# A graph attention layer: normalized probabilities with beta on the diagonal, and a GpSimd add into the stream

## What was changed

The exponentials are multiplied by the inverse of their totals while they are still 128 x 128, and beta is added on the diagonal in the same instruction, so that `attend` gives att @ hw + beta * hw in PSUM. VectorE clips that from PSUM into `low`, ScalarE takes the exponential, GpSimd adds the exponential to the stream, and VectorE adds max(pO, 0) from PSUM. The -1 of ELU moves into the bias of the second layer (one small GpSimd instruction). The buffers u and bhw are gone. The order of the steps changes on TensorE, ScalarE and VectorE. The diff is cut to its core, and the bodies of VectorE are written in one line each; after the last group VectorE does the add of the exponential itself.

```diff
# prepare: one constant
+            dve.wait_ge(ident_ready, 1)
+            dve.tensor_scalar(c.beta_ident[:], c.ident[:], c.beta[:], None, ALU.mult).then_inc(beta_ready, 1)
...
# TensorE
             def turn_probs(g):
-                pe.wait_ge(prob_ready, g * GB + GB)
+                pe.wait_ge(scaled, g * GB + GB)
...
             def attend(g, p):
                 pe.wait_ge(probT_ready, g + 1)
                 pe.wait_ge(hw_ready, g * 2 + 2)
-                need(pe, u_ready, g * GB)
+                need(pe, x_ready, g * 2)
...
             def body(g, p):          # after token_rows(g + 1), turn_tokens(g + 2)
+                if exists(g + 1):
+                    scores(g + 1)
                 turn_probs(g)
                 if exists(g + 1):
-                    scores(g + 1)
                     project(g + 1, 1 - p)
...
# ScalarE
             def elu_exp(g):
-                act.wait_ge(low_ready, g + 1)
-                need(act, x_ready, g)
+                act.wait_ge(low_ready, g * 2 + 2)
+                need(act, ex_added, g)
                 act.activation(ex[:], low[:], ACT.Exp).then_inc(ex_ready, 1)
...
             def body(g, p):
                 if exists(g + 1):
                     take_rows(g + 1)
+                if not isinstance(g, int) or g > 0:
+                    elu_exp(g - 1)
                 if exists(g + 2):
                     take_hT(g + 2, p)
                 if exists(g + 1):
                     take_scores(g + 1)
-                if not isinstance(g, int) or g > 0:
-                    elu_exp(g - 1)
                 take_probT(g)
                 if exists(g + 3):
                     norm(g + 3, 1 - p)
                 if exists(g + 1):
+                    probs(g + 1)
                     take_hw(g + 1, 1 - p)
-                    ...
-                    probs(g + 1)
...
# GpSimd
-            def scale_hw(g, p):
-                pool.wait_ge(hw_ready, g * 2 + 2)
-                need(pool, u_ready, (g - 1) * GB)
-                pool.tensor_tensor(bhw[p][:], hw[p][:], bcast(c.beta[:].to_broadcast([128, GB]), D), ALU.mult
-                                   ).then_inc(bhw_ready, 1)
+            def add_exp(g):
+                pool.wait_ge(ex_ready, g + 1)
+                xg = c.x[:, bass.ds(g * GB, GB), :]
+                pool.tensor_tensor(xg, xg, ex[:], ALU.add).then_inc(ex_added, 1)
...
             def body(g, p):
-                if exists(g, G - 2):
-                    pool.wait_ge(u_ready, g * GB + GB)
-                    need(pool, ex_ready, g)
-                    settle(pool, c.settled_pool)
-                    pool.tensor_scalar(low[:], u[:], 0.0, None, ALU.min).then_inc(low_ready, 1)
+                if not isinstance(g, int) or g > 0:
+                    add_exp(g - 1)
                 if exists(g + AHEAD):
                     norm_factors(pool, c, norm_in, g + AHEAD)
-                if exists(g + 1, G - 1):
-                    scale_hw(g + 1, 1 - p)
...
# VectorE
-            def combine(g, p):        # u = pO * rtotal + bhw, four instructions
+            def scale_probs(g):
                 dve.wait_ge(rtotal_ready, g + 1)
                 for b in range(GB):
+                    dve.scalar_tensor_tensor(prob[:, b, :], prob[:, b, :], rtotal[:, b:b + 1], c.beta_ident[:],
+                                             ALU.mult, ALU.add).then_inc(scaled, 1)
             def clip(g):
+                need(dve, ex_ready, g)
+                for k in range(2):
+                    dve.wait_ge(o_ready, g * 2 + k + 1)
+                    dve.tensor_scalar(flat(low[:, 2 * k:2 * k + 2, :]), pO[k][:], 0.0, None, ALU.min
+                                      ).then_inc(low_ready, 1)
-            def elu(g):               # ex = max(u, 0) + ex
             def residual(g):
-                dve.wait_ge(elu_ready, g + 1)
-                xg = flat(c.x[:, bass.ds(g * GB, GB), :])
-                dve.scalar_tensor_tensor(xg, flat(ex[:]), -1.0, xg, ALU.add, ALU.add).then_inc(x_ready, 1)
+                dve.wait_ge(ex_added, g + 1)
+                for k in range(2):
+                    xk = flat(c.x[:, bass.ds(g * GB + 2 * k, 2), :])
+                    dve.scalar_tensor_tensor(xk, pO[k][:], 0.0, xk, ALU.max, ALU.add).then_inc(x_ready, 1)

             def body(g, p):
-                leaky_scores(g + 1); invert_totals(g); mask_scores(g + 1); elu(g - 1); maxima(g + 1)
-                residual(g - 1); combine(g, p); norm_statistics(in, g + AHEAD); norm_statistics(out, g - 1)
-                norm_moments(in, g + AHEAD); norm_moments(out, g - 1)
+                invert_totals(g); scale_probs(g); clip(g - 1); norm_statistics(in, g + AHEAD)
+                leaky_scores(g + 1); mask_scores(g + 1); maxima(g + 1); norm_moments(in, g + AHEAD)
+                residual(g - 1); norm_statistics(out, g - 1); norm_moments(out, g - 1)
```

More of the change, by code:

```diff
@@ L109, in prepare @@
         bank = ctx.enter_context(nc.psum_tensor("prep_bank", [128, 512], F32))
-        adj_landed, w_landed, cleared, ident_ready, transposed, evacuated, mask_half, prod_ready, wa_ready = map(sem, (
+        adj_landed, w_landed, cleared, ident_ready, transposed, evacuated, mask_half, prod_ready, wa_ready, beta_ready = map(sem, (
             'adj_landed', 'w_landed', 'cleared', 'ident_ready', 'transposed', 'evacuated', 'mask_half', 'prod_ready',
-            'wa_ready'))
+            'wa_ready', 'beta_ready'))
         block = ctx.enter_context(nc.Block())
@@ L229, in layer0 @@
         hw = [sb(f"hw{p}", [128, GB, D]) for p in range(2)]
-        bhw = [sb(f"bhw{p}", [128, GB, D]) for p in range(2)]
         leak, e, prob = sb("leak", [128, GB, N]), sb("e", [128, GB, N]), sb("prob", [128, GB, N])
@@ L236, in layer0 @@
         sb("lead_rows", [128, 40])
-        u, low, ex = sb("u", [128, GB, D]), sb("low", [128, GB, D]), sb("ex", [128, GB, D])
+        low, ex = sb("low", [128, GB, D]), sb("ex", [128, GB, D])
         w_raw = {k: sb(f"raw_{k}", [128, C, 2 * D]) for k in ('w3', 'w4', 'w5')}
@@ L255, in layer0 @@
         (straight_landed, gated_landed, biases_landed, sums_ready, turned_ready, gated_hi, gated_lo, straight_hi,
-         straight_lo, biases_ready, last_bhw_ready, bv_wide_ready, bv_out_ready, bias3_ready) = map(sem, (
+         straight_lo, biases_ready, bv_wide_ready, bv_out_ready, bias3_ready) = map(sem, (
             'straight_landed', 'gated_landed', 'biases_landed', 'sums_ready', 'turned_ready', 'gated_hi', 'gated_lo',
-            'straight_hi', 'straight_lo', 'biases_ready', 'last_bhw_ready', 'bv_wide_ready', 'bv_out_ready',
+            'straight_hi', 'straight_lo', 'biases_ready', 'bv_wide_ready', 'bv_out_ready',
             'bias3_ready'))
[L260 to L265, removed]
+        (normed, rows_ready, rows_taken, t_ready, hT_ready, s_ready, w_ready, hw_ready, leak_ready, lrelu_ready, e_ready, top_ready,
+         prob_ready, rtotal_ready, scaled, pt_ready, probT_ready, o_ready, low_ready, ex_ready, ex_added,
+         x_ready) = map(sem, (
+            'normed', 'rows_ready', 'rows_taken', 't_ready', 'hT_ready', 's_ready', 'w_ready', 'hw_ready', 'leak_ready', 'lrelu_ready', 'e_ready',
+            'top_ready', 'prob_ready', 'rtotal_ready', 'scaled', 'pt_ready', 'probT_ready', 'o_ready',
+            'low_ready', 'ex_ready', 'ex_added', 'x_ready'))
         block = ctx.enter_context(nc.Block())
@@ L423, in take_hw @@
                 need(act, o_ready, (g - 1) * 2)
-                need(act, bhw_ready, g - 1)
                 for k in range(2):
@@ L500, in _ @@
             norm(2, 0)
+            probs(0)
             take_hw(0, 0)
-            probs(0)
             over_groups(act, body, peel=4)
@@ L546, in _ @@
                 norm_factors(pool, c, norm_in, g)
-            scale_hw(0, 0)
             over_groups(pool, body, peel=PEEL)
@@ L551, in _ @@
                 pool.tensor_tensor(out[:], b_raw[one][:], b_raw[other][:], ALU.add).then_inc(biases_ready, 1)
+            pool.tensor_scalar(c.bias1[:], c.bias1[:], -1.0, None, ALU.add).then_inc(c.bias1_ready, 1)
             norm_factors(pool, c, norm_out, G - 1)
@@ L573, in invert_totals @@
                 dve.wait_ge(prob_ready, g * GB + GB)
-                need(dve, u_ready, g * GB)
+                need(dve, scaled, g * GB)
                 dve.reciprocal(rtotal[:], total[:]).then_inc(rtotal_ready, 1)
-            def combine(g, p):
+            def scale_probs(g):
                 dve.wait_ge(rtotal_ready, g + 1)
[L579 to L584, removed]
                 for b in range(GB):
[L586 to L589, removed]
+                    dve.scalar_tensor_tensor(prob[:, b, :], prob[:, b, :], rtotal[:, b:b + 1], c.beta_ident[:],
+                                             ALU.mult, ALU.add).then_inc(scaled, 1)
             def clip(g):
-                dve.wait_ge(u_ready, g * GB + GB)
-                dve.wait_ge(ex_ready, g)
-                dve.tensor_scalar(low[:], u[:], 0.0, None, ALU.min).then_inc(low_ready, 1)
```

(45 more changed lines are left out.)

## What the kernel has to compute

```python
h = relu(layernorm(x))                       # 64 x 128 x 256
hw = h @ W                                   # 256 x 256 weight
s1, s2 = hw @ a1, hw @ a2
e = leaky_relu(s1[:, :, None] + s2[:, None, :], 0.2) * adj
att = softmax(e, axis=2)                     # 128 x 128 for each batch
x = x + elu(att @ hw + beta * hw)
```

## Where the time went without the edit

| what | value |
|---|---|
| time, median of 3 runs | 1465.67 us (1465.55 to 1467.01) |
| time of the profiled execution, and its span | 1465.81 us, 1464.0 us |
| whole span: TensorE, VectorE, ScalarE, GpSimd busy | 96%, 73%, 67%, 32% |
| first layer, 100 to 120 us: TensorE, VectorE, ScalarE, GpSimd busy | 19.27, 19.57, 17.16, 18.82 of 20 us |
| start of `combine` (L587) in two turns that follow | 108.16 and 118.41 us |
| VectorE in one turn: `combine` (four instructions together) | 1.65 us |
| VectorE in one turn: first half of ELU (L614), residual (L620) | 1.22, 2.47 us |
| VectorE in one turn: leaky (L562), mask (L566), maxima (L570) | 0.68, 0.69, 0.68 us |
| VectorE in one turn: each of two sets of statistics, and of moments | 1.39, about 0.37 us |
| GpSimd: clip (L536), product with beta (L520), mean of one | 2.77, 2.38 us |
| TensorE's granted clock from 80 to 180 us | 1.00 |

### Profiler output for the unedited kernel

One profiled execution on the slowest core, in us unless ns is written; L12 is line 12 of the kernel. 1 busy time (PEld: TensorE's weight loads), 2 busy tenths in 40 slices (PEclk: granted clock), 3 DMA queues, 4 the chain that ended last, 5 costly groups with the idle time before them and its releaser, 6 DMA issues. The chain is left out here.

```text
span 1464.0 us, 27802 instructions
## 1 busy us (share of the span) xinstructions
PE 1399.1 (96%) x9561; PEld 1188.3 (81%) x9561; DVE 1074.7 (73%) x2017; ACT 978.0 (67%) x1826; POOL 467.3 (32%) x494
## 2 busy tenths in 40 slices
PE   4999969999999999999999999999997999999997
PEld 2666669888888888888888888888886888888886
DVE  3799989946665766756766667667667898898895
ACT  4888866555665656656566565656556888888885
POOL 2589978700000000100100001001005556655664
PEclk9999989999999999999999999999998999999998
DMA  9100000000000000000000000000000000000001
GB/s 311 37 0 0 0 1 1 0 1 1 1 1 0 0 0 0 0 0 0 0 0 0 0 0 0 0 0 1 1 1 8 24 21 29 21 21 29 21 25 34
DMA packets 23086, 21.63 MB, mean 15 GB/s; under 512 B 3328, under 2 KB 22144, under 8 KB 23040
## 3 DMA queue, kind: packets, MB, share of 16 engines
q1 hardware_dynamic: 23040, 21.05, 4.4%
HBM read 12.66 MB, written 8.39 MB: 14 GB/s over the span
## 5 line engine op out<-in xcount | busy, mean ns | idle before, releaser
L197 POOL TENSOR_TENSOR l_ve<-l_mv,eps 128x4 f32<-128x4 f32 x32 | 14.9, 465 | 773.2 <-DVE l_mv L189 773.0
L1178 DVE TENSOR_TENSOR l_aT_lo<-l_pT,l_aT_hi 128x512 fp32r<-128x512 f32 x94 | 63.6, 690 | 120.8 <-ACT l_aT_hi L1093 120.8
L1531 POOL TENSOR_TENSOR l_logit<-l_logit,l_top 128x512 f32<-128x512 f32 x128 | 131.8, 1040 | 61.3 <-DVE l_top L1575 56.3
L1570 DVE TENSOR_TENSOR l_logit<-l_pS,mask 128x512 f32<-128x512 f32 x128 | 84.7, 683 | 41.3 <-PE l_pS L1355 41.2
L1186 DVE TENSOR_TENSOR l_d<-l_hv,l_hT 128x1024 f32<-128x1024 f32 x48 | 58.8, 1225 | 74.6 <-ACT l_hv L1101 74.2
L1101 ACT ACTIVATE l_hv<-l_pH,bh 128x512 f32<-128x512 f32 x96 | 66.2, 689 | 68.1 <-PE l_pH L960 68.1
L1107 ACT ACTIVATE l_hT_hi<-l_hT 128x512 fp32r<-128x512 f32 x64 | 39.5, 633 | 103.4 <-DVE l_hT L1194 103.4
L1476 ACT ACTIVATE l_prob<-l_logit 128x512 f32<-128x512 f32 x128 | 80.6, 630 | 33.5 <-POOL l_logit L1531 31.1
L1000 PEld LDWEIGHTS l_pT<-adjT,l_nat 128*128 128x128 f32 x752 | 90.0, 191 | 5.4 <-issue 2.9
L1093 ACT ACTIVATE l_aT_hi<-l_pT 128x512 fp32r<-128x512 f32 x94 | 54.2, 592 | 59.5 <-PE l_pT L1000 59.5
L1000 PE MATMUL l_pT<-adjT,l_nat 128*128 128x128 f32 x752 | 92.0, 275 | 0.0
(11 more groups left out here) (259 smaller groups left out, 4553.0 us busy)
## 6 DMA issues: line engine op xcount, KB each, us to landing
x_stream<-in_x SPq DMA_DIRECT2D x16, 512.0 KB, 8.2
out<-x_stream SPq DMA_DIRECT2D x32, 256.0 KB, 2.1
l_raw_w<-in_L_gnn_w_w SPq DMA_DIRECT2D x3, 512.0 KB, 8.4
l_raw_u<-in_L_gnn_u_w SPq DMA_DIRECT2D x2, 256.0 KB, 8.5
a_bc<-in_L_gnn_a SPq DMA_DIRECT2D x1, 256.0 KB, 4.0
W<-in_L_gnn_W SPq DMA_DIRECT2D x1, 256.0 KB, 4.6
l_L_gnn_Wq<-in_L_gnn_Wq SPq DMA_DIRECT2D x1, 256.0 KB, 8.5
l_L_gnn_Wk<-in_L_gnn_Wk SPq DMA_DIRECT2D x1, 256.0 KB, 8.0
```

The source lines that it names most:

```text
L1178: dve.tensor_tensor(aT[1][:, k, :], pT[k][:], aT[0][:, k, :].bitcast(F32), ALU.subtract).then_inc(a_lo_ready, 1)
L1531: pool.tensor_tensor(logit[:, r], logit[:, r], bcast(top[:, r], N), ALU.subtract).then_inc(shifted, 1)
L1570: dve.tensor_tensor(logit[:, r], pS[r][:].rearrange("p (m n) -> p m n", n=N), bcast_mid(c.mask[:], M), ALU.add).then_inc(masked, 1)
```

## Measured

The edit cost 1.1% of the run time.

The changed kernel takes 1482.12 us (median of 4 runs, 1478.48 to 1484.01) against 1466.34 us before (4 runs, 1465.55 to 1468.32): a ratio of 1.0106, 95% interval 1.0081 to 1.0130. It is slower by 15.8 us.

A forecast was written before the change was run, and what follows sets the result against it. A loop of waits closed by attend's PSUM banks, not VectorE's work, bounds the first layer: 1.45 us more in some 15 turns is 22 us, the end about 2 us shorter, so 1465.7 + 20 = 1486 us, range 1474 to 1496.

The forecast's parts named there:

- VectorE is relieved, and it doesn't matter.: First layer: VectorE, busy 19.56 of 20 us, loses 5.3 us of old work a turn, but the freed time becomes idle.
- The relief of 1.7 us a turn: VectorE, first layer: time freed a turn after new scalings, clips and residual halves, estimated at 1.0, 1.3 and 1.35 us.
- The loop sums to 11.7 to 11.9 us.: First layer, token rows round to attend: step times sum to 11.9 us, about 11.7 with overlap, and set the turn.
- The path goes through the hT copies and the leak.: Within the loop: after the exponential (1.06 us) come hT copies 1.05, leak 0.60, then leaky, mask and maxima about 2.0.
- A turn before is 10.25 us.: First layer of the old kernel: two combine starts lie 10.25 us apart, so each turn loses 1.45 us.
- Some 15 turns lose the same.: First layer: each of some 15 turns gets 1.45 us longer, 22 us in all.
- The end gets 2 us shorter.: End of the first layer: about 2 us shorter, taken off the 22 us lost in the turns.
- The strongest rival, TensorE at its own 9.6 us a turn and 1457 us.: First layer: copies or maxima come earlier, the loop closes faster, the turn falls to TensorE's own work; chance of faster 0.12.

## Review

### Why the prediction was right

The forecast was 1486 us, slower by 20 us; measured were 1482.1 us, slower by 15.8. The mechanism is the forecast one in the main: a loop of waits, closed by attend's PSUM banks, sets the turn. One branch of that loop was missed, and two terms of the sum were off in opposite directions.

The main cause of the measured outcome: attend writes into the one set of PSUM banks from which the residual of the group before now reads, and that residual stands on VectorE behind the maxima of scores that TensorE can only begin after the last attend. In the trace after, TensorE stands still 18.8 us in 14 waits for that residual. With attend's output put into one bank for each parity of the group, so that this wait fell away and all instructions stayed (half of the products are then lost from the result), the kernel took 1473.4 us: 8.7 of the 15.8 us come from this wait. With the loop left closed but two of its links shortened (the leak copy moved up, GpSimd's add halved, so that half of the exponentials are missing) it took 1466.8 us. What stays with the banks separated is 4.8 us in the first twelve turns, where the trace shows a second loop of about 11 us (clip, exponential, leak, maxima, residual, statistics, scaling, clip), and 5.7 us in the last three turns, less 2.7 us from an earlier start and a shorter end. That second loop was not opened cleanly: a kernel that broke it up, with TensorE's transposes ahead of its scores besides, got a third of 11.01 us in its place and took 1478.4 us.

- *VectorE is relieved, and it doesn't matter.* Right in direction: its busy time fell from 10.2 to 9.0 us a turn. The new work was sized well, the residual halves together 1.25 us where 1.35 were estimated. The relief of 1.7 us a turn was too high, it measured 1.1 us, in part because the old long residual was taken at 2.47 us: that was its longest, the shortest took 1.21 and the mean of twelve 2.2 us.
- *The loop sums to 11.7 to 11.9 us.* Right to 3%: turns of 11.25 to 11.74 us, 11.56 in the mean. TensorE stands still 0.75 to 1.17 us before each of these attends, forecast over a microsecond.
- *The path goes through the hT copies and the leak.* This step was only half the truth. With the leak taken 0.6 us earlier, the time stayed (1480.9 us). A second branch is as long: exponential, GpSimd's add of 2.37 us, and the mask, which ended 0.55 us after that add even where it began 0.54 us earlier in the turn; with the add at half length besides, the kernel took 1466.8 us. The prediction counted the mask at its undisturbed 0.69 us and left the add out. It came out near the mark by luck, because the two branches differ by only 0.16 us (mask of 0.85 and 0.69 us).
- *A turn before is 10.25 us.* Mis-sized: this was the distance of one pair of turns. The first twelve turns before take 9.86 to 11.07 us, with one of 12.60 us at a lower TensorE clock, and their mean is 10.46 us. The loss in a turn is so 1.11 us and not 1.45, 13.3 us in twelve turns.
- *Some 15 turns lose the same.* The last three lost 9.1 us together, between 2.2 and 3.8 us each: there attend waited up to 4.61 us for the residual, with the clock at its lower level for part of the time (granted 0.50 from 200 to 204 us). The two errors cancel, by luck: 22.4 us between first and last attend, 22 forecast.
- *The end gets 2 us shorter.* It got 4.6 us shorter, from 14.50 to 9.90 us between the start of the last attend and the last moments; the combine, which took 1.65 us there, is gone. With 0.8 us of earlier start and 1.0 us in the later layers that makes 16 us, as the span shows.
- *The strongest rival, TensorE at its own 9.6 us a turn and 1457 us.* It did not come, since the loop did not close faster. Even the kernels with attend's wait gone reached 9.86 us only in single turns, at the start or right behind a turn at a lower clock, and 10.86 to 11.20 us in the mean: other waits set their turn. Restoring TensorE's old order alone changed no steady turn (11.56 us).

That the last turns and the clock there cost what they do is read from the trace and was not tested by itself.

### What to carry to other kernels

When a change frees the busiest engine, write down the new waits as a loop: for each buffer that is reused, who must be done before the next writer, and which in-order queues that reader stands in. If the loop's sum of durations is above the old turn, the freed time turns into idle time; merging a combine into a product is paid for by holding the PSUM bank until the last reader. Before putting a long GpSimd instruction into such a loop, look at which VectorE steps with two SBUF operands run beside it, and take the old turn's length, and the length of each instruction that goes, as a mean over many turns and not from one. Where one loop is opened, sum the next ones before expecting the busiest engine's own pace: here loops of about 11 us stood right behind the one of 11.6 us.

### What the hardware showed beyond that

Mask against add. A VectorE instruction with two SBUF operands took 0.69 us alone and up to 1.40 us beside GpSimd's add; the row over 60 to 180 us of the kernel with the leak moved up (least, median, largest ns) next to the same step there with one operand in PSUM:

```profile
L551 DVE TENSOR_TENSOR l_e<-y,l_leak x11: 690/692/692, 59.8 to 175.7; 128x512 f32<-128x512 f32 x11
...
L555 DVE TENSOR_TENSOR l_e<-l_e,adj x11: 1139/1345/1395, 60.5 to 176.5; 128x512 f32<-128x512 f32 x11
```

The kernel before had the same in its own trace. Ten of its twelve masks between 60 and 180 us took 0.69 us, but the one at 82.54 us took 2.10 us: GpSimd's product with beta ran from 82.20 to 84.09 us, and the mask ended 0.55 us after it, the same distance as after the add in the changed kernel and in the one with the leak moved up.

TensorE's clock. In this layer it fell now and then to the lower of its two levels, 1.2 of 2.4 GHz: between 60 and 180 us in one turn before (TensorE busy 115.0 of 120 us), in none of the changed kernel and of its three variants in which attend still waits for the residual (103.2 to 109.9 us busy), and in two to four turns of each of the three variants with attend's output in one bank per parity (111.7 to 112.3 us). A turn with such a stretch took 12.5 to 13.5 us, against 9.9 to 11.3 otherwise, but the turn behind it was often shorter for it. In the kernel before, the projection of 16 records shows it:

```profile
69.45 5.41 PE L316 MATMUL l_pW<-W,l_hT 128*128 128x256 f32 x16
```

5.41 us in place of 3.72, with a granted clock of 0.72 from 68 to 72 us. In the two cases looked at closely, the four microseconds before the fall had idle time in them (busy 2.62 of 4 us at 100 us of the kernel that broke up the second loop too, 3.30 of 4 at 116 us of the one that only separated the banks), but the changed kernel has such stretches too (2.83 of 4 at 108 us) and kept its full clock. What decides it stays open. The Trainium skill, page "TensorE: Matmul & The Clock Gate", section "What's actually happening", states that the gate passes half or all of the pulses, nothing between. The trace agrees as far as it goes: no window read here shows less than 0.50, and in the changed kernel the stretch from 200 to 204 us has exactly that.
